# First stage of an image layer: where mean and variance are summed, where the norm is applied, and who computes a third conv tap

## The chip, the cores and the metric

The kernel runs on one core of a Trainium2 chip. Its engines are TensorE (PE, weight loads PEld), VectorE (DVE), ScalarE (ACT), GpSimd (POOL) and SyncE (SP, which issues DMAs). Each works through its own list of instructions in order; they meet at semaphores. The metric is the time of one execution on the device, in microseconds. The kernel before takes 4902.97 us (median of 3 runs).

## What is computed

The input is x of 8 images, 256 channels, 64 x 64 positions. The layer norms x over its channels, sends it through a deformable convolution, adds the result to x, and then through a routed feed-forward part. The change touches only what comes first:

```python
m = mean(x, axis=1); s = var(x, axis=1)          # over the 256 channels
xn = (x - m) / sqrt(s + 1e-6)
v  = xn (as positions x channels) @ vp_w.T + vp_b
om_in = xn                         # the conv works on the normed image
dw = depthwise 3x3 conv of om_in + dw_b
om = dw @ om_w.T + om_b            # offsets and masks of 8 groups x 9 points
...                                # v sampled at the offsets, weighted by the masks
```

## The kernel before

`conv_features` is the first stage. A chunk is 512 positions of one image (8 chunks an image, 64 in all); a tile is 128 positions (4 a chunk). Every engine runs the same sequence of steps, written by hand: `stream` calls `step(i, e, s)` for each, and `stage(i, e, s, lag)` says which chunk an engine has in which stage of a software pipeline. The lags are LOAD -2, NORM -1, VALUE 0, DIAG 7, CONV 8, OFFSETS 9, WEIGHTS 10, SUMS 11, SPLIT 12, LOWEST 13. So the first image runs through LOAD, NORM and VALUE alone; from the second image on, a step also has the conv of the chunk that came eight steps before, and what follows it. At the end five steps and more run without new chunks.

The instructions of a step that matter here, by their lines before:
- NORM: TensorE sums the channels with a matrix of 1/256 (L377, into psM), VectorE subtracts the mean from X in place (L498), ScalarE squares it (L290).
- VALUE: TensorE sums the squares (L364), ScalarE takes the root (L255, STD), VectorE the reciprocal (L489, RSTD). TensorE multiplies X with the value weights (L370, four tiles into psVal), VectorE scales and adds the bias (L451, VS), SP stores VS. TensorE turns the tiles (L396, into psVal again, or psK in the first image), and ScalarE writes them into XL, scaled by RSTD (L283).
- DIAG and CONV: a 3x3 depthwise conv of the chunk. Two taps are TensorE's (L404, diagonal matrices, into psF); the other seven are VectorE's, one instruction for each tap and half of the channels (L442, adding into psF; the last pair writes F). `u` counts these fourteen.
- OFFSETS: TensorE (L350, L354) in two parts, ScalarE copies them out (L248).
- WEIGHTS and SUMS: five ScalarE instructions (L263 to L268, TENT), VectorE's product MTX (L477), GpSimd's products (L320, and three RM at L327), and eight additions into K on VectorE (L466).
- SPLIT and LOWEST: K is turned on TensorE (L385), split into three bfloat16 parts on ScalarE (L274, L293), VectorE (L505, KS) and GpSimd (L314).

VectorE's list mixes these: after the last five convs comes one addition each, then L498, three more additions, L505, L476, L477. VS and reciprocal stand between earlier convs.

Of the kernel before, what the change touches and what calls it, by code (L numbers as in the profile page):

```python
# [35 lines left out]
def conv_features(nc, x, dw_w, dw_b, om_w, om_b, vp_w, vp_b, ident_d, mean_d,  # L36
# [3 lines left out]

    B, C, HW = x.shape
# [15 lines left out]
    PE_TAPS = (0, 1)  # L57
    DVE_TAPS = tuple(t for t in range(9) if t not in PE_TAPS)
    DWN = KC * len(DVE_TAPS)
    with ExitStack() as ctx:  # L60
# [24 lines left out]
        SQ = sb("SQ", [P, KC, N])  # L85
# [17 lines left out]
        psM = ps("psM", [P, N])  # L103
        psV = psM[:, :NT]
        psVal = ps("psVal", [P, NT, C])
# [6 lines left out]
        mean_done, sub_done, sq_done, var_done = sem("mean_done"), sem("sub_done"), sem("sq_done"), sem("var_done")  # L112
        std_done, rstd_done = sem("std_done"), sem("rstd_done")
# [12 lines left out]
        LOAD, NORM, VALUE, DIAG, CONV = -2, -1, 0, NCH - 1, NCH  # L126
# [28 lines left out]
        def turned_into(i):  # L155
            return psK[:].rearrange("p h (t c) -> p (h t) c", c=C) if isinstance(i, int) and i == 0 else psVal[:]
# [11 lines left out]
        @block.sync  # L168
        def _(sp):
            sp.wait_ge(zeroed, 1)  # L170
            loads = [(ident[:], ident_d), (mean_w[:], mean_d),
                     (dw_sb[:], dw_w.rearrange("(h p) t -> p h t", p=P)), (dwb_sb[:], dw_b),
                     (om_sb[:], om_w.rearrange("(h p) o -> p h o", p=P)),
                     (vp_sb[:], vp_w.rearrange("(h p) o -> p h o", p=P)),
                     (omb_sb[0:1], om_b.partition_broadcast(1)), (omb_sb[32:33], om_b.partition_broadcast(1)),
                     (vpb_bc[:], vp_b.partition_broadcast(P))]
            for dst, src in loads:
                sp.dma_start(dst, src).then_inc(const_in, 16)

            def step(i, e, s):  # L180
                for n, c, q, par in stage(i, e, s, LOWEST):
                    sp.wait_ge(ks_ready, q + 1)
                    sp.dma_start(taps_t[n, :, :, N * c:N * (c + 1)].rearrange("r p w -> p r w"),
                                 KB[:, c % 2].rearrange("p r h w -> p (r h) w")).then_inc(ks_st[c % 2], 16)
                for n, c, q, par in stage(i, e, s, VALUE):
                    sp.wait_ge(v_ready, q + 1)
                    for r in range(2):
                        y = HALO + RC * c + r
                        sp.dma_start(
                            v_pad[n, y:y + 2 * NT - 1:2, HALO:HALO + W, :].rearrange("t w c -> w t c"),  # L190
                            VS[W * r:W * (r + 1), c % 2]).then_inc(v_st[c % 2], 16)
                for n, c, q, par in stage(i, e, s, OFFSETS):
                    sp.wait_ge(om_out, 2 * q + 2)
                    sp.dma_start(om_raw[n, NT * c:NT * (c + 1)].rearrange("t p o -> p t o"), OMS[:, c % 2]) \
                        .then_inc(om_st[c % 2], 16)
                for n, c, q, par in stage(i, e, s, LOAD):
                    reach(sp, turned, q - 1)
                    sp.dma_start(X[:, c % 2], x[n, :, N * c:N * (c + 1)].rearrange("(h p) w -> p h w", p=P)) \
                        .then_inc(x_in[c % 2], 16)

            stream(sp, step)
            for k in range(2):
                sp.wait_ge(v_st[k], 16 * B * NCH)
                sp.wait_ge(ks_st[k], 8 * B * NCH)
                sp.wait_ge(om_st[k], 8 * B * NCH)

        @block.scalar
        def _(act):
# [42 lines left out]
            def step(i, e, s):  # L251
                for n, c, q, par in stage(i, e, s, VALUE):
                    act.wait_ge(var_done, q + 1)
                    reach(act, rstd_done, q)
                    nc.scalar.activation(STD[:], psV, ACT.Sqrt, bias=eps[:]).then_inc(std_done, 1)  # L255
                    fill(n, c)
# [14 lines left out]
                for n, c, q, par in stage(i, e, s, SPLIT):  # L271
                    act.wait_ge(tr_mm, q + 1)
                    reach(act, ks_st[c % 2], stores(n, c, 16))
                    nc.scalar.activation(by_place(KB[:, c % 2, 0]), in_rows(psK[:]), ACT.Copy).then_inc(ks_high, 1)  # L274
                offsets(i, e, s, 1)
                for n, c, q, par in stage(i, e, s, VALUE):
                    act.wait_ge(turned, q + 1)
                    act.wait_ge(rstd_done, q + 1)
                    if not isinstance(n, int) or n >= 2:
                        act.wait_ge(dw_step, (n - 1) * (NCH * DWN))  # L280
                    for t in range(NT):
                        dst = XL[:, par, t % KC, 1:1 + H, 1:1 + W].rearrange("p y (k m) -> p y k m", m=XM)
                        last = nc.scalar.activation(dst[:, :, :, LR * c + t // KC],  # L283
                                                    turned_into(i)[:, t].rearrange("p (y k) -> p y k", y=H), ACT.Copy,
                                                    scale=RSTD[:, c % 2, t:t + 1])
# [50 lines left out]
        def _(pe):  # L336
            pe.wait_ge(zeroed, ZEROS)
            pe.wait_ge(const_in, CONSTS)
            pe.wait_ge(prep, 1)
# [3 lines left out]
            pe.wait_ge(prep, 6)  # L343

# [14 lines left out]
            def step(i, e, s):  # L359
                for n, c, q, par in stage(i, e, s, VALUE):  # L360
                    pe.wait_ge(sq_done, q + 1)
                    for t in range(NT):
                        for h in range(KC):
                            last = nc.tensor.matmul(psV[:, t:t + 1], SQ[:, h, P * t:P * (t + 1)], mean_w[:, 0:1],  # L364
                                                    start=(h == 0), stop=(h == KC - 1))
                    last.then_inc(var_done, 1)
                    reach(pe, v_ready if isinstance(q, int) and q <= NCH else xl_done, q)
                    for t in range(NT):
                        for h in range(KC):
                            last = nc.tensor.matmul(psVal[:, t], X[:, c % 2, h, P * t:P * (t + 1)], vp_sb[:, h],  # L370
                                                    start=(h == 0), stop=(h == KC - 1))
                    last.then_inc(v_mm, 1)
                for n, c, q, par in stage(i, e, s, NORM):
                    pe.wait_ge(x_in[c % 2], stores(n, c, 16) + 16)
                    reach(pe, std_done, q)
                    for h in range(KC):
                        last = nc.tensor.matmul(psM[:], mean_w[:], X[:, c % 2, h], start=(h == 0), stop=(h == KC - 1))  # L377
                    last.then_inc(mean_done, 1)
                offsets(i, e, s, 0)
                for n, c, q, par in stage(i, e, s, SPLIT):  # L380
# [8 lines left out]
                offsets(i, e, s, 1)  # L389
                for n, c, q, par in stage(i, e, s, VALUE):  # L390
                    pe.wait_ge(v_ready, q + 1)
                    if isinstance(i, int) and i == 0:
                        reach(pe, xl_done, q)
                    for t in range(NT):
                        for h in range(KC):
                            last = nc.tensor.transpose(turned_into(i)[:, t, P * h:P * (h + 1)],  # L396
                                                       X[:, c % 2, h, P * t:P * (t + 1)], ident[:])
                    last.then_inc(turned, 1)
                for n, c, q, par in stage(i, e, s, DIAG):
# [13 lines left out]
        def _(dve):  # L413
            dve.wait_ge(zeroed, ZEROS)
            dve.wait_ge(const_in, CONSTS)
            for h in range(KC):
# [28 lines left out]
            def value(i, e, s, t):  # L445
                for n, c, q, par in stage(i, e, s, VALUE):
                    if t == 0:
                        dve.wait_ge(v_mm, q + 1)
                        dve.wait_ge(rstd_done, q + 1)
                        reach(dve, v_st[c % 2], stores(n, c, 32))  # L450
                    ins = nc.vector.scalar_tensor_tensor(VS[:, c % 2, t], psVal[:, t], RSTD[:, c % 2, t:t + 1],  # L451
                                                         vpb_bc[:], ALU.mult, ALU.add)
                    if t == NT - 1:
                        ins.then_inc(v_ready, 1)
# [24 lines left out]
            def step(i, e, s):  # L479
# [3 lines left out]
                for u in range(DWN):  # L483
                    conv(i, e, s, u)
                    if u == 3:
# [8 lines left out]
                for n, c, q, par in stage(i, e, s, NORM):  # L494
                    dve.wait_ge(x_in[c % 2], stores(n, c, 16) + 16)
                    dve.wait_ge(mean_done, q + 1)
                    xs = X[:, c % 2]
                    nc.vector.tensor_tensor(xs, xs, psM[:].unsqueeze(1).broadcast_to([P, KC, N]), ALU.subtract) \  # L498
                        .then_inc(sub_done, 1)
# [1345 lines left out]
```

## Time and profile before

| | |
|---|---|
| three runs | 4894.30, 4902.97, 4904.24 us |
| the profiled execution | 4890.89 us, span 4889.3 us |
| first stage, about | 0 to 1360 us of the span |
| busy over the whole span | PE 78%, DVE 57%, ACT 44%, POOL 27% |
| granted clock of TensorE, mean over the span | 0.833 |

Times in a row of the timeline are counted from the span's start. A row gives start, duration, engine, line, operation, what it writes and reads, and the form; "x4" are four in a row, merged. In brackets stands how long the engine had been idle before, and whose signal ended that. Instructions of one engine overlap a little at their ends, so what one costs is the distance from its start to the next one's.

### The profile page before, as it was taken

To read this page: it belongs to the slowest core of one execution; us is meant where nothing else is said; L and a number is where in the kernel's file an instruction comes from. 1 tells how busy PE (TensorE), PEld (TensorE's weight loads), DVE (VectorE), ACT (ScalarE), POOL (GpSimd) and SP (SyncE) were. 2 spreads that over 40 slices of the span, in tenths; PEclk is the share of its full clock that TensorE was granted. 3 is DMA by queue.
4 is the path that set the end of the run, shared out by engine and by line. 5 is a ranking of instruction groups with operands and counts; after the bars stand their busy time and mean duration, and the time that the engine had idled before them with its cause. 6 is when DMAs were issued, how large, how long until landed. Compare 5 with 4: busy or idle time off the path is not lost. (4 is left out here: it accounts for less than half of the span.)

```text
span 4889.3 us, 96481 instructions
## 1 busy us (share of the span) xinstructions
PE 3834.9 (78%) x33202; PEld 3201.9 (65%) x33202; DVE 2765.0 (57%) x5709; ACT 2152.3 (44%) x3576; POOL 1306.8 (27%) x1237
## 2 busy tenths in 40 slices
PE   7898889897446767666677669999999999996233
PEld 5666666665234555554666669999999999996222
DVE  1799999999623333333566655555555555553222
ACT  2355555554312222221222256666666666664222
POOL 0255554555501111111455500000000000002565
PEclk7999999998668777887555589999999999997555
DMA  3455555553267888886444444443443443434777
GB/s 108 133 162 161 168 169 165 166 163 121 69 183 216 223 220 222 223 222 192 133 138 140 140 149 142 139 156 135 141 154 134 150 146 135 158 136 129 246 246 244
DMA packets 526225, 803.75 MB, mean 164 GB/s; under 512 B 48282, under 2 KB 377852, under 8 KB 520820
## 3 DMA queue, kind: packets, MB, share of 16 engines
q1 hardware_dynamic: 418244, 497.19, 33.3%
q0 software_dynamic: 54000, 171.49, 10.7%
q10 hardware_dynamic: 53696, 131.29, 8.8%
q8 instruction: 177, 2.90, 0.3%
q14 instruction: 108, 0.88, 0.1%
HBM read 502.35 MB, written 297.47 MB: 164 GB/s over the span
## 5 line engine op out<-in xcount | busy, mean ns | idle before, releaser
L1545 DVE TENSOR_TENSOR h_split<-HM,h_split 128x512 fp32r<-128x512 f32 x568 | 386.8, 691 | 481.9 <-ACT h_split L1510 481.9
L1448 PE MATMUL psY<-w_split,h_split 128*128 128x256 f32 x2272 | 633.7, 279 | 0.0
L1449 PE MATMUL psY<-w_split,h_split 128*128 128x256 f32 x2272 | 627.7, 276 | 0.0
L1450 PE MATMUL psY<-w_split,h_split 128*128 128x256 f32 x2272 | 627.5, 276 | 0.0
L1528 ACT ACTIVATE HM<-psH,b_sb 128x512 f32<-128x512 f32 x568 | 390.6, 688 | 534.5 <-PE psH L1450 534.5
L442 DVE SCALAR_TENSOR_TENSOR psF<-XL,dw_sb,psF 128x512 f32<-128x512 f32 x768 | 547.3, 747 | 15.2 <-PE psF L404 14.0
L1435 POOL DMA_DIRECT2D ye<-Y x71 | 54.1, 762 | 1565.2 <-DVE Y L1572 1520.4
L1448 PE MATMUL psH<-x_split,w_split 128*128 128x512 f32 x1136 | 442.0, 389 | 8.1 <-DVE w_split L1545 8.1
L1450 PE MATMUL psH<-x_split,w_split 128*128 128x512 f32 x1136 | 448.1, 394 | 0.0
L1449 PE MATMUL psH<-x_split,w_split 128*128 128x512 f32 x1136 | 446.1, 393 | 0.0
L798 PE MATMUL psD<-A,V 120*32 120x48 f32 (+1 forms) x11264 | 202.1, 230 | 301.5 <-DMA V<-v_pad 189.0
L1449 PEld LDWEIGHTS psY<-w_split,h_split 128*128 128x128 f32 x2272 | 426.9, 188 | 0.0
L1448 PEld LDWEIGHTS psY<-w_split,h_split 128*128 128x128 f32 x2272 | 426.7, 188 | 0.0
L1450 PEld LDWEIGHTS psY<-w_split,h_split 128*128 128x128 f32 x2272 | 426.5, 188 | 0.0
L798 PEld LDWEIGHTS psD<-A,V 120*32 120x32 f32 x11264 | 170.0, 127 | 357.1 <-issue 340.8
L404 PE MATMUL psF<-XL,dw_diag 128*128 128x512 f32 x512 | 287.8, 714 | 147.0 <-DVE F L442 140.2
L673 DVE COPY A<-psA 120x384 f32<-120x384 f32 (+2 forms) x384 | 185.0, 508 | 385.4 <-PE psA L781 380.8
L327 POOL TENSOR_TENSOR RM<-MTX,TENT 128x864 f32<-128x864 f32 (+1 forms) x192 | 372.1, 1969 | 0.0
L1694 PE MATMUL p_psT<-p_ident,YG 128*128 128x128 f32 x512 | 126.0, 427 | 280.6 <-DVEq L1738 280.6
L1510 ACT ACTIVATE h_split<-HM 128x512 fp32r<-128x512 f32 x568 | 345.5, 621 | 0.0
L1545 DVE TENSOR_TENSOR w_split<-w_sb,w_split 128x2048 fp32r<-128x2048 f32 x142 | 319.1, 2289 | 44.0 <-ACT w_split L1516 44.0
L1182 POOL DMA_INDIRECT xe<-XT,IDX x256 | 246.7, 964 | 242.2 <-ACT XT L1163 112.3
(177 smaller groups left out, 7888.8 us busy)
## 6 DMA issues: line engine op xcount, KB each, us to landing
w_sb<-in_w SPq DMA_DIRECT2D x142, 1024.0 KB, 8.1
V<-v_pad SPq DMA_DIRECT2D x704, 120.0 KB
taps_t<-KB SPq DMA_DIRECT2D x64, 768.0 KB, 3.7
KT<-taps_t ACTq DMA_DIRECT2D x144, 288.0 KB, 6.9
xe<-zero ACTq DMA_DIRECT2D x40, 1024.0 KB
p_XR<-xe SPq DMA_DIRECT2D x71, 512.0 KB, 4.6
ye<-Y POOLq DMA_DIRECT2D x71, 512.0 KB, 4.4
X<-in_x SPq DMA_DIRECT2D x64, 512.0 KB, 5.1
```

The costliest lines, as they stand in the source:

```text
L327: nc.gpsimd.tensor_tensor(RM[:, k, :, first:], mtx, ty[:, :, first:], ALU.mult).then_inc(rm_done, 1)
L404: last = nc.tensor.matmul(psF[:, h], dw_diag[:, k, h], XL[:, par, h, RC * c + t // 3:RC * c + t // 3 + RC, t % 3:t % 3 + W], start=(k == 0 ...
L442: nc.vector.scalar_tensor_tensor(out, src, dw_sb[:, h, t:t + 1], acc, ALU.mult, ALU.add) \
L673: nc.vector.tensor_copy(dst, src).then_inc(a_out[1], 1)
L798: last = nc.tensor.matmul(psD[CG * g:CG * (g + 1), r % 2, NPOS * bx:NPOS * bx + size], V[:, s % 2, k, P * h + CG * g:P * h + CG * (g + 1)] ...
L1182: pool.indirect_dma_start(out=xe, out_offset=bass.IndirectOffsetOnAxis(ap=IDX[:, c % 2, t:t + 1], axis=0), in_=XT[:, c % 2, t], in_offset= ...
L1448: nc.tensor.matmul(out, a[0], b[0], start=start, stop=False)
L1449: nc.tensor.matmul(out, a[0], b[1], start=False, stop=False)
L1450: return nc.tensor.matmul(out, a[1], b[0], start=False, stop=stop)
L1510: nc.scalar.activation(HS[:, 0, m], HM[:, m % HB], ACT.Copy).then_inc(h_high, 1)
L1528: nc.scalar.activation(HM[:, m % HB], psH[:, m % 2], ACT.Relu, bias=B1[:, s, m:m + 1]) \
L1545: return nc.vector.tensor_tensor(part, whole, high, ALU.subtract)
```

## The change

Mean and variance are taken from turned tiles. TensorE turns the four tiles of a chunk one step earlier (the stage is now called TURN, lag -1) into a tensor of their own, psX (psK for every second chunk of the first image). ScalarE sums each tile's rows with a copy that has an accumulator (SUM), VectorE makes the negative mean (NM), ScalarE squares with NM as bias and an accumulator (SSQ) and takes the root. VectorE makes the reciprocal and NB = NM x RSTD. XL is then written as RSTD x tile + NB, from the same turned tiles. X itself is no longer changed: L498, L290, L364 and L377 are gone.

The value weights are centred once, at the start: TensorE sums their channels, VectorE subtracts. So X needs no subtraction there. psVal holds two tiles instead of four, and the values come in two halves, each waiting for the VS of the half before.

A third tap is TensorE's (PE_TAPS), so VectorE has six taps, twelve convs. The reciprocal stands after the second conv, NB after the third, VS after the fourth, fifth, eighth and ninth, NM after the last but one. ScalarE writes XL ahead of the split of K; sums and squares come behind it.

```diff
-    PE_TAPS = (0, 1)
+    PE_TAPS = (0, 1, 2)
...
-        psM = ps("psM", [P, N])
-        psV = psM[:, :NT]
-        psVal = ps("psVal", [P, NT, C])
+        psX = ps("psX", [P, NT, C])
+        psVal = ps("psVal", [P, 2, C])
... ScalarE
-                for n, c, q, par in stage(i, e, s, NORM):
-                    act.wait_ge(sub_done, q + 1)
-                    reach(act, var_done, q)
-                    nc.scalar.activation(SQ[:], X[:, c % 2], ACT.Square).then_inc(sq_done, 1)
...
+                for n, c, q, par in stage(i, e, s, TURN):
+                    act.wait_ge(turned, q + 1)
+                    for t in range(NT):
+                        last = nc.scalar.activation(JUNK[:, 0, t], turned_into(n, c)[:, t], ACT.Copy, accum_out=SUM[:, t:t + 1])
+                    last.then_inc(row_sum, 1)
+                offsets(i, e, s, 1)
+                for n, c, q, par in stage(i, e, s, TURN):
+                    act.wait_ge(neg_mean, q + 1)
+                    for t in range(NT):
+                        last = nc.scalar.activation(JUNK[:, 1, t], turned_into(n, c)[:, t], ACT.Square, bias=NM[:, t:t + 1],
+                                                    accum_out=SSQ[:, t:t + 1])
+                    last.then_inc(row_ssq, 1)
+                    act.wait_ge(row_ssq, q + 1)
+                    reach(act, rstd_done, q)
+                    nc.scalar.activation(STD[:], SSQ[:], ACT.Sqrt, bias=eps[:], scale=1.0 / C).then_inc(std_done, 1)
... TensorE
+            for h in range(KC):
+                last = nc.tensor.matmul(psX[:, 0], mean_w[:], vp_sb[:, h], start=(h == 0), stop=(h == KC - 1))
+            last.then_inc(vp_mm, 1)
...
+            def value(i, e, s, r):
                 for n, c, q, par in stage(i, e, s, VALUE):
+                    reach(pe, v_ready, 2 * q + r)
+                    for t in range(2 * r, 2 * r + 2):
...
+                value(i, e, s, 0)
                 offsets(i, e, s, 0)
+                value(i, e, s, 1)
...
+                for n, c, q, par in stage(i, e, s, TURN):
+                    pe.wait_ge(x_in[c % 2], stores(n, c, 16) + 16)
+                    reach(pe, xl_done, q - 1 if isinstance(n, int) and n == 0 else q)
... VectorE
-                    if u == 3:
+                    if u == 1:
                         for n, c, q, par in stage(i, e, s, VALUE):
                             dve.wait_ge(std_done, q + 1)
                             reach(dve, xl_done, q - 1)
                             nc.vector.reciprocal(RSTD[:, c % 2], STD[:]).then_inc(rstd_done, 1)
-                    if 5 <= u < 5 + NT:
-                        value(i, e, s, u - 5)
+                    if u == 2:
+                        for n, c, q, par in stage(i, e, s, VALUE):
+                            dve.wait_ge(rstd_done, q + 1)
+                            nc.vector.tensor_tensor(NB[:, c % 2], NM[:], RSTD[:, c % 2], ALU.mult).then_inc(nb_done, 1)
+                    if u in (3, 4, 7, 8):
+                        value(i, e, s, (3, 4, 7, 8).index(u))
+                    if u == DWN - 2:
+                        for n, c, q, par in stage(i, e, s, TURN):
+                            dve.wait_ge(row_sum, q + 1)
+                            nc.vector.tensor_scalar(NM[:], SUM[:], -1.0 / C, None, ALU.mult).then_inc(neg_mean, 1)
...
-                    nc.vector.tensor_tensor(xs, xs, psM[:].unsqueeze(1).broadcast_to([P, KC, N]), ALU.subtract) \
-                        .then_inc(sub_done, 1)
```

VectorE, the end of a step in the second image, before (L442 are convs, L466 additions into K):

```order
L442 SCALAR_TENSOR_TENSOR F<-XL,dw_sb,psF 128x512
L466 TENSOR_TENSOR K<-K,RM 128x32x3x3
L498 TENSOR_TENSOR X<-X,psM 128x1024
L466 TENSOR_TENSOR K<-K,RM 128x32x3x3 x3
L505 TENSOR_TENSOR KS<-psK,KB 128x1024
```

And the part from the first addition to KS now (L455 are convs, L464 VS, L479 additions):

```order
L479 TENSOR_TENSOR K<-K,RM 128x32x3x3
L455 SCALAR_TENSOR_TENSOR psF<-XL,dw_sb,psF 128x512
L464 SCALAR_TENSOR_TENSOR VS<-psVal,RSTD,vpb_bc 128x256
L479 TENSOR_TENSOR K<-K,RM 128x32x3x3
L455 SCALAR_TENSOR_TENSOR psF<-XL,dw_sb,psF 128x512
L479 TENSOR_TENSOR K<-K,RM 128x32x3x3
L455 SCALAR_TENSOR_TENSOR F<-XL,dw_sb,psF 128x512
L512 TENSOR_SCALAR NM<-SUM 128x4
L479 TENSOR_TENSOR K<-K,RM 128x32x3x3
L455 SCALAR_TENSOR_TENSOR F<-XL,dw_sb,psF 128x512
L479 TENSOR_TENSOR K<-K,RM 128x32x3x3 x4
L520 TENSOR_TENSOR KS<-psK,KB 128x1024
```

L498 is out of this part, and one VS (the fourth) and NM are in it; the convs in it are four in both.

VectorE, the beginning of a step, before:

```order
L477 TENSOR_TENSOR MTX<-OMS,TENT 128x864
L442 SCALAR_TENSOR_TENSOR psF<-XL,dw_sb,psF 128x512 x4
L489 RECIPROCAL RSTD<-STD 128x4
L442 SCALAR_TENSOR_TENSOR psF<-XL,dw_sb,psF 128x512 x2
L451 SCALAR_TENSOR_TENSOR VS<-psVal,RSTD,vpb_bc 128x256
```

And now:

```order
L490 TENSOR_TENSOR MTX<-OMS,TENT 128x864
L455 SCALAR_TENSOR_TENSOR psF<-XL,dw_sb,psF 128x512 x2
L502 RECIPROCAL RSTD<-STD 128x4
L455 SCALAR_TENSOR_TENSOR psF<-XL,dw_sb,psF 128x512
L506 TENSOR_TENSOR p_NB<-NM,RSTD 128x4
L455 SCALAR_TENSOR_TENSOR psF<-XL,dw_sb,psF 128x512
L464 SCALAR_TENSOR_TENSOR VS<-psVal,RSTD,vpb_bc 128x256
```

Reciprocal and first VS moved forward by two convs, and NB (p_NB) stands between them.

ScalarE, the part of a step behind the five TENT instructions, before:

```order
L248 ACTIVATE OMS<-psO 128x432
L274 ACTIVATE KB<-psK 128x1024
L248 ACTIVATE OMS<-psO 128x432
L283 ACTIVATE XL<-psVal,RSTD 128x64x4 x4
L290 ACTIVATE SQ<-X 128x1024
L293 ACTIVATE KB<-KS 128x1024
L255 ACTIVATE STD<-psM,eps 128x4
```

And now:

```order
L256 ACTIVATE OMS<-psO 128x432
L282 ACTIVATE XL<-psX,p_NB,RSTD 128x64x4 x4
L290 ACTIVATE KB<-psK 128x1024
L294 ACTIVATE JUNK,SUM<-psX 128x256 x4
L256 ACTIVATE OMS<-psO 128x432
L300 ACTIVATE JUNK,SSQ<-psX,NM 128x256 x4
L305 ACTIVATE STD<-SSQ,eps 128x4
L308 ACTIVATE KB<-KS 128x1024
```

The copy of KS (L293, now L308) had one square in front of it; now four squares and the root are in front of it, and XL stands ahead of the first part of the split.

## Rows read from the trace of the kernel before

**Rows 1.** Busy time by stretch: all engines; then KS (L505) alone.

```profile
core 0: us, PE busy (x) PEld busy (x) DVE busy (x) ACT busy (x) POOL busy (x), PEclk, DMA share, GB/s
225.00:1146.00 921.00, 826.68 (x3902) 614.93 (x3903) 878.40 (x1552) 485.27 (x800) 481.87 (x300) 0.96 0.52 165
...
225.00:1146.00 921.00, 60.86 (x51) 0.96 0.52 165
```

**Rows 2.** Timeline of one step in the fifth image, all engines.

```profile
606.54 0.49 DVE L466 TENSOR_TENSOR K<-K,RM 128x288 f32<-128x288 f32 x1 [0.67 <-POOL RM L327]
...
611.13 1.21 DVE L498 TENSOR_TENSOR X<-X,psM 128x1024 f32<-128x1024 f32 x1
...
613.67 1.21 DVE L505 TENSOR_TENSOR KS<-psK,KB 128x1024 f32<-128x1024 f32 x1
...
614.87 1.05 DVE L477 TENSOR_TENSOR MTX<-OMS,TENT 128x864 f32<-128x864 f32 x1
614.92 1.06 ACT L293 ACTIVATE KB<-KS 128x1024 bf16<-128x1024 f32 x1 [1.49 <-DVE KS L505]
...
616.05 2.13 POOL L314 TENSOR_TENSOR KB<-KS,KB 128x1024 bf16<-128x1024 f32 x1 [8.65 <-ACT KB L293]
...
618.15 0.85 POOL L320 TENSOR_TENSOR K<-MTX,TENT 128x288 f32<-128x288 f32 x1
...
618.95 5.84 POOL L327 TENSOR_TENSOR RM<-MTX,TENT 128x576 f32<-128x576 f32 x3
...
624.83 0.48 DVE L466 TENSOR_TENSOR K<-K,RM 128x288 f32<-128x288 f32 x1 [0.69 <-POOL RM L327]
```

**Rows 3.** Timeline of a step near the end, without new chunks.

```profile
1180.59 1.22 DVE L505 TENSOR_TENSOR KS<-psK,KB 128x1024 f32<-128x1024 f32 x1
...
1191.76 0.48 DVE L466 TENSOR_TENSOR K<-K,RM 128x288 f32<-128x288 f32 x1 [1.66 <-POOL RM L327]
...
1197.86 1.22 DVE L505 TENSOR_TENSOR KS<-psK,KB 128x1024 f32<-128x1024 f32 x1
```

**Rows 4.** Timeline, VectorE in the step of rows 2.

```profile
615.84 2.72 DVE L442 SCALAR_TENSOR_TENSOR psF<-XL,dw_sb,psF 128x512 f32<-128x512 f32 x4
...
621.96 0.47 DVE L451 SCALAR_TENSOR_TENSOR VS<-psVal,RSTD,vpb_bc 128x256 f32<-128x256 f32 x1
...
622.35 0.73 DVE L442 SCALAR_TENSOR_TENSOR psF<-XL,dw_sb,psF 128x512 f32<-128x512 f32 x1
```

**Rows 5.** Timeline, TensorE in the step of rows 2.

```profile
609.83 3.70 PE L404 MATMUL psF<-XL,dw_diag 128*128 128x512 f32 x8 [2.31 <-DVE F L442]
...
613.48 1.95 PE L364 MATMUL psM<-mean_w,SQ 128*128 128x1 f32 x16
...
615.29 3.70 PE L370 MATMUL psVal<-vp_sb,X 128*128 128x256 f32 x16
...
618.83 1.88 PE L377 MATMUL psM<-X,mean_w 128*128 128x512 f32 x4
```

**Rows 6.** First steps: reciprocals (L489) by stretch, then timeline rows.

```profile
23.00:128.00 105.00, 1.24 (x7) 0.74 0.38 117
...
23.41 0.18 DVE L489 RECIPROCAL RSTD<-STD 128x4 f32<-128x4 f32 x1 [3.70 <-ACT STD L255]
...
35.72 5.39 PE L370 MATMUL psVal<-vp_sb,X 128*128 128x256 f32 x16
...
128.10 0.18 DVE L489 RECIPROCAL RSTD<-STD 128x4 f32<-128x4 f32 x1 [6.49 <-ACT STD L255]
...
229.84 0.17 DVE L489 RECIPROCAL RSTD<-STD 128x4 f32<-128x4 f32 x1
```

**Rows 7.** Groups of ScalarE: count, then busy us, mean ns, idle before.

```profile
L1163 ACT ACTIVATE XT<-psT,NB,RS 128x256 f32<-128x256 f32 x256 | 123.4, 562 | 258.6 <-DMA xe<-XT,IDX 221.2 <-DVE NB L1221 37.4
...
L675 ACT ACTIVATE A<-psA 120x256 f32<-120x256 f32 x64 | 22.2, 383 | 66.3 <-PE psA L781 65.5
...
L267 ACT ACTIVATION_READ_ACCUMULATOR OVER<-TENT,minus 128x1 f32 x64 | 12.1, 189 | 0.0
```

More of the change, by code:

```diff
@@ L84, in conv_features @@
         X = sb("X", [P, 2, KC, N])
-        SQ = sb("SQ", [P, KC, N])
+        JUNK = sb("JUNK", [P, 2, NT, C], BF16)
+        SUM = sb("SUM", [P, NT])
+        SSQ = sb("SSQ", [P, NT])
+        NM = sb("NM", [P, NT])
+        NB = sb("p1_NB", [P, 2, NT])
         eps = sb("eps", [P, 1])
@@ L153, in reach, with turned_into @@
                 eng.wait_ge(which, count)
-        def turned_into(i):
-            return psK[:].rearrange("p h (t c) -> p (h t) c", c=C) if isinstance(i, int) and i == 0 else psVal[:]
+        def turned_into(n, c):
+            if isinstance(n, int) and n == 0 and c % 2:
+                return psK[:].rearrange("p h (t c) -> p (h t) c", c=C)
+            return psX[:]
         def in_rows(ap):
@@ L196, in step @@
                 for n, c, q, par in stage(i, e, s, LOAD):
-                    reach(sp, turned, q - 1)
+                    reach(sp, v_mm, 2 * (q - 1))
                     sp.dma_start(X[:, c % 2], x[n, :, N * c:N * (c + 1)].rearrange("(h p) w -> p h w", p=P)) \
@@ L270, in step @@
                 offsets(i, e, s, 0)
[L271 to L275, printed above, removed]
                 for n, c, q, par in stage(i, e, s, VALUE):
-                    act.wait_ge(turned, q + 1)
-                    act.wait_ge(rstd_done, q + 1)
+                    act.wait_ge(nb_done, q + 1)
                     if not isinstance(n, int) or n >= 2:
@@ L357, in offsets, with step @@
                     last.then_inc(om_mm, 1)
-            def step(i, e, s):
+            def value(i, e, s, r):
                 for n, c, q, par in stage(i, e, s, VALUE):
-                    pe.wait_ge(sq_done, q + 1)
-                    for t in range(NT):
+                    reach(pe, v_ready, 2 * q + r)
+                    for t in range(2 * r, 2 * r + 2):
                         for h in range(KC):
[L364 to L370, printed above, removed]
+                            last = nc.tensor.matmul(psVal[:, t % 2], X[:, c % 2, h, P * t:P * (t + 1)], vp_sb[:, h],
                                                     start=(h == 0), stop=(h == KC - 1))
                     last.then_inc(v_mm, 1)
[L373 to L378, printed above, removed]
+            def step(i, e, s):
+                value(i, e, s, 0)
                 offsets(i, e, s, 0)
+                value(i, e, s, 1)
                 for n, c, q, par in stage(i, e, s, SPLIT):
@@ L415, in _ @@
             dve.wait_ge(const_in, CONSTS)
+            dve.wait_ge(vp_mm, 1)
+            for h in range(KC):
+                nc.vector.tensor_tensor(vp_sb[:, h], vp_sb[:, h], psX[:, 0], ALU.subtract).then_inc(vp_done, 1)
             for h in range(KC):
```

40 lines of the change are left out of this document (18 added, 22 removed).

## The prediction

> **What bounds the kernel now.** I read the views in this order: busy time by stretch, the timeline of one step, the same of a step without new chunks, then the stage's first image. The change touches only the first stage. It works in steps, one per chunk of 512 positions; the sums KS mark them. Fifty-one of these lie between 225.0 and 1146.0 us [rows 1], so fifty steady steps take 921 us, 18.4 each (18.3 without a few longer ones at image and loop ends).
>
> VectorE is busy for 878.4 of the 921 us [rows 1]. Read alone, that says that VectorE is the bound. The timeline of one step says otherwise. The first addition into K (L466) waits 0.7 us for GpSimd's RM in every step [rows 2], and from there a closed loop can be followed: additions from 606.54, KS at 613.67, ScalarE's copy of KS at 614.92, GpSimd's L314 at 616.05, L320 at 618.15, the three RM products from 618.95, the next step's first addition at 624.83. That is 18.29 us, the whole step. From KS to the next addition it is 11.16 us, on ScalarE and GpSimd; from the addition to KS it is 7.13 us, on VectorE.
>
> The trace holds a test of this. In the last steps no new chunk comes in: neither the subtraction L498 (which stands inside the VectorE part) nor the four VS instructions (which stand outside it) are there. If VectorE's total set the pace, some 1.1 + 1.6 us would go. The step is 17.27 us (KS at 1180.59 and 1197.86), 1.02 less, and the wait for RM grows to 1.66 us [rows 3]. So only what stands between the first addition and KS counts.
>
> **The change, part by part: the steady step.** Slots on VectorE, from start to start: a conv (L442) 0.66 us, from four in 2.72 of which the last takes 0.75; a VS 0.39, from 621.96 to 622.35 [rows 4]; a 128x4 operation at most 0.18, from seven in 1.24 [rows 6], and I take 0.09, as the next one starts before it ends. Away go two convs (1.32) and L498 (1.13 as a slot, from 611.13 on); NM and NB come. VectorE's own work falls by some 2.3 us to about 15.3.
>
> That is not what the step gives back. The four convs between first addition and KS are still four; L498 leaves that part, and the fourth VS and NM come into it. So I start from the row that has neither: 17.27 + 0.39 + 0.09 = 17.75 us, against 18.28. That is 0.53 for each of fifty steps: **26.5 us**. VectorE then waits for RM by about 2.3 us: it reaches the addition 8.8 us after KS, and RM is there after 11.16.
>
> For this the new links have to be in time. Count from the start of KS.
> - TensorE: the diagonal products of a third tap add four of 0.43 us (eight in 3.70) [rows 5], so that they take some 5.4 us from the end of the last-but-one conv, at -2.9. Away go L364 (1.95) and L377 (1.88) [rows 5]. Busy time per step was 826.7/921 x 18.28 = 16.4 us [rows 1]; it becomes 16.4 - 3.8 + 1.7 = 14.3. The products are ready at +2.5, and the conv that needs them has its slot at +2.8: hidden. If the clock fell to the lower level here they would take twice as long. The granted clock is 0.96 in these steps with a wait of 2.31 us in each [rows 1, 5]; the longest wait afterwards (from the second offsets, done at +12.4, to the last-but-one conv) is about as long, so I leave the clock.
> - Values: psVal holds two tiles only, so the second half (half of 3.70) waits for two VS. It ends at +8.5, just as the third VS has its slot at +8.4: 0.1 us, in front of a wait of 2.3.
> - ScalarE: one sum or square over 256 columns was not seen. Its nearest rows are a plain copy out of PSUM (22.2/64 = 0.35 us) and one with scale and bias tiles (123.4/256 = 0.48), plus 0.19 for reading an accumulator [rows 7]. I take 0.54 for a sum and 0.67 for a square; four are 2.2 and 2.7. XL ends at about +9, the turned tiles are there at +10.4, the sums at +13.1, and NM has its slot at +14.7. The squares end at +17.7, the root at +18.0; the copy of KS is due at +19.0. Both have a microsecond or more of slack, so this costs nothing.
>
> **The first image.** Here nothing but the new chunks runs, and each step is one chain over all engines: 128.10 - 23.41 = 104.7 us for seven reciprocals [rows 6], 14.96 a step. The chain after: reciprocal, NB and two VS 1.3; second half of the values, half of L370's 5.4 or 1.85 at full clock [rows 5, 6]: 1.85 to 2.7, up to 3.4 with the clock at its lower level throughout; turning eight tiles 1.1 to 2.0; four sums 2.2; NM with its waits 0.25; four squares 2.7; root and way back to the reciprocal 0.4. That is 9.8 to 12.3 us. Since TensorE now stands still for some 3 us in each such step, and the clock is 0.74 on average even now [rows 6], I take 11.5: 7 x 3.5 = **24.5 us**.
>
> Before the first chunk, the centring of the weights stands in a row: four products of a kind that took 1.7 to 1.8 us (four L370 of 0.4 us at the lower clock), two subtractions of about 0.4, and their waits: **+2.9 us**. Turned chunk and root need about as long as the old chain did.
>
> **The six steps between** (first convs, no RM yet) take 229.84 - 128.10 = 101.7 us [rows 6]. TensorE and VectorE follow one another there: products 5.4, then ten convs 6.6, four VS 1.6, two small ones 0.2: 13.8, with three additions 15.0; with some slow clock at first I take 14.9. Six of these are 89.5: **12 us** less (5 to 17).
>
> The last steps keep their 17.27, later stages do the same work. Sum: 2.9 - 24.5 - 12 - 26.5 = -60 us. The profiled execution took 4890.9 us around a span of 4889.3, 12 us under the median of 4903; I put the sum on the median: **4843 us**.
>
> **Rivals.**
> 1. *GpSimd keeps VectorE out (slower).* NB reads two tiles in SBUF (NM and RSTD), and its slot is at +4.25, while GpSimd runs L314, L320 and RM back to back from +2.4 to +11.1. Before, no VectorE instruction with two SBUF inputs met one of these: the additions start when RM ends, and L477 (614.87, 1.05 us) ends just before L314 at 616.05 [rows 2]. So the trace shows no price. Bounds: none, or a wait to the end of RM, 6.9 us. Up to 2.3 us are hidden by the wait for RM; at 6.9 the first addition comes 4.6 us late, a step is 22.3, and 50 x 4.0 = 200 us are lost against 33 gained at the start: about 5070. If NB gets in when L314 ends, it waits 0.3 us and nothing shows. I take that, since nothing in the trace says that it has to queue behind GpSimd's later instructions too; chance of the loss 0.07. The Trainium skill (SBUF — State Buffer, Who interferes with whom) says that a VectorE instruction with two SBUF inputs contends with a GpSimd one that reads SBUF, and that the later one is blocked until the earlier finishes; no run here shows it yet.
> 2. *ScalarE's sums are dearer (slower).* From NM over the squares (4x), root and copy of KS back to NM a loop closes: 14.2 + 4x. It passes 17.75 at x = 0.89 and the old step at x = 1.02. At 1.1 it is 18.6, 16 us lost there, and the first image gains nothing: about 4915. The rows speak for 0.5 to 0.7. Chance 0.05.
> 3. *Half of it.* The chain of the first image is held by something else (X landing late, the clock), and only the steady steps gain: about 4875. Chance 0.08.
> 4. *VectorE's total is the bound after all*, so that 15.3 counts: 50 x 3.0 = 150 us, and 33 at the start: about 4720. The last steps of rows 3 speak against it. Chance 0.02.
>
> **How the numbers follow.** The forecast has 0.78; it is likeliest, so 4843 stands. Its ends: first image 9.8 and 12.3 (-36 and -19 us), steps between -17 and -5, steady 0.45 to 0.60 (-22 and -30): 4903 - 80 = 4823 and 4903 - 43 = 4860. To take in rival 3 and the spread of the runs (about 10 us) the range is 4815 to 4875. A measurement tells 0.2%, 10 us, from no change. Faster: forecast, rivals 3 and 4, 0.88; slower: rivals 1 and 2 without their mild ends, 0.09; same 0.03.
>
> **What would show it.** Between 225 and 1100 us KS comes every 17.7 to 17.8 us and the first addition waits some 2.3 us for RM; a wait of NB, or a late copy of KS behind the root, would be rivals 1 and 2. The reciprocals of the first image come 10 to 12 us apart. The last steps must stay at 17.27; if they move, I have the loop wrong.

## The result, and the profile after

The changed kernel takes **4827.6 us** in the median of four runs (4813.4 to 4831.3), the kernel before 4898.6 (four runs, 4893.7 to 4904.2). The ratio is 0.9856, with a 95% interval of 0.9828 to 0.9885. The forecast was 4843, within 4815 to 4875. The profiled execution of the changed kernel took 4813.4 us around a span of 4811.8, the lowest of the four; the one of before has a span of 4889.3.

Busy time by stretch in the kernel after, with the columns of [rows 1]: all engines, then KS (now L520) alone, then the reciprocals (now L502) alone.

```profile
core 0: us, PE busy (x) PEld busy (x) DVE busy (x) ACT busy (x) POOL busy (x), PEclk, DMA share, GB/s
177.00:1077.00 900.00, 745.70 (x3098) 522.38 (x3097) 800.38 (x1499) 616.58 (x1550) 481.98 (x300) 0.96 0.53 169
...
177.00:1077.00 900.00, 60.74 (x50) 0.96 0.53 169
...
24.00:90.00 66.00, 1.25 (x7) 0.84 0.55 175
```

Against [rows 1], fifty steps take 900.7 us (first KS at 176.8, fifty-first at 1077.5) instead of 920.9. VectorE's busy time fell by 78 us in this stretch, yet only 20 came back: it is not the bound. Against [rows 6], seven steps of the first image take 66.3 us instead of 104.7. The last step of the stage, marked by the last GpSimd product from KS (L329, before L314), ends at 1290.5 instead of 1357.9: 67.4 us of the gain lie in the first stage. The 10 us that the span gains beyond them lie in stages whose code is the same, and the runs of this kernel lie as far apart.

A steady step of the kernel after, timeline of all engines, to be held against [rows 2].

```profile
539.86 1.22 DVE L520 TENSOR_TENSOR KS<-psK,KB 128x1024 f32<-128x1024 f32 x1
541.11 1.06 ACT L308 ACTIVATE KB<-KS 128x1024 bf16<-128x1024 f32 x1 [1.83 <-DVE KS L520]
542.24 2.14 POOL L329 TENSOR_TENSOR KB<-KS,KB 128x1024 bf16<-128x1024 f32 x1 [7.41 <-ACT KB L308]
...
544.06 0.34 DVE L506 TENSOR_TENSOR p_NB<-NM,RSTD 128x4 f32<-128x4 f32 x1
...
545.14 5.83 POOL L342 TENSOR_TENSOR RM<-MTX,TENT 128x576 f32<-128x576 f32 x3
...
551.01 0.48 DVE L479 TENSOR_TENSOR K<-K,RM 128x288 f32<-128x288 f32 x1 [1.93 <-POOL RM L342]
...
554.68 5.42 PE L414 MATMUL psF<-XL,dw_diag 128*128 128x512 f32 x12 [2.72 <-DVE F L455]
...
556.70 0.30 ACT L305 ACTIVATE STD<-SSQ,eps 128x4 f32<-128x4 f32 x1
...
557.58 1.21 DVE L520 TENSOR_TENSOR KS<-psK,KB 128x1024 f32<-128x1024 f32 x1
```

The loop of [rows 2] is still there. From KS to the next first addition it takes 11.15 us (539.86 to 551.01; before 11.16), on ScalarE and GpSimd. From the addition to KS it takes 6.57 us (before 7.13), on VectorE. VectorE now waits 1.93 us for RM instead of 0.67. Twenty-nine of the fifty steps are like this one, 17.75 us on average.

Eighteen more take 17.99. One of them, timeline of the kernel after:

```profile
572.40 7.12 PE L414 MATMUL psF<-XL,dw_diag 128*128 128x512 f32 x12 [2.73 <-DVE F L455]
...
575.30 1.22 DVE L520 TENSOR_TENSOR KS<-psK,KB 128x1024 f32<-128x1024 f32 x1
...
579.56 0.76 DVE L455 SCALAR_TENSOR_TENSOR psF<-XL,dw_sb,psF 128x512 f32<-128x512 f32 x1 [1.34 <-PE psF L414]
...
580.59 5.80 POOL L342 TENSOR_TENSOR RM<-MTX,TENT 128x576 f32<-128x576 f32 x3
580.94 1.18 DVE L506 TENSOR_TENSOR p_NB<-NM,RSTD 128x4 f32<-128x4 f32 x1
...
586.72 0.47 DVE L479 TENSOR_TENSOR K<-K,RM 128x288 f32<-128x288 f32 x1
...
593.29 1.22 DVE L520 TENSOR_TENSOR KS<-psK,KB 128x1024 f32<-128x1024 f32 x1
```

The same twelve diagonal products take 7.12 us instead of 5.42, since the granted clock is at its lower level (1.2 GHz) for part of them. The conv that needs them waits 1.34 us. So NB, three places later on VectorE, no longer meets the end of L329 but the first RM product, and takes 1.18 us instead of 0.34. VectorE reaches the addition without any wait, 11.42 us after KS instead of 11.15. That is the 0.27 us of these steps: the conv's 1.34 and NB's further 0.84 are together some 0.25 more than the 1.93 us that VectorE has to spare.

The other three steps take 20.1, 21.8 and 20.1. Two of them are the same thing, larger. The clock stays at its lower level twice as long, and the timeline of the first shows:

```profile
352.43 8.48 PE L414 MATMUL psF<-XL,dw_diag 128*128 128x512 f32 x12 [2.73 <-DVE F L455]
...
362.34 1.93 DVE L506 TENSOR_TENSOR p_NB<-NM,RSTD 128x4 f32<-128x4 f32 x1
```

Two convs wait for these products, 0.38 and 2.24 us, NB then takes 1.93, and the addition comes 13.54 us after KS. Only the step of 21.8 stands at a loop end: VectorE branches back at 518.0, and then VectorE and ScalarE stand still for 2.6 and 2.4 us without waiting for any engine. The kernel before has one at its loop end as well (21.6), and two of 19.7, in which the products of two steps in a row ran slowly.

The first image, timeline of the kernel after:

```profile
35.20 0.18 DVE L502 RECIPROCAL RSTD<-STD 128x4 f32<-128x4 f32 x1 [2.33 <-ACT STD L305]
...
36.41 2.48 PE L383 MATMUL psVal<-vp_sb,X 128*128 128x256 f32 x8 [3.62 <-DVE VS L464]
38.69 1.91 PE L405 MATMUL psX<-p_ident,X 128*128 128x128 f32 x8
...
40.64 0.38 ACT L294 ACTIVATE JUNK<-psX 128x256 bf16<-128x256 f32 x1 [2.58 <-PE psX L405]
...
42.24 0.17 DVE L512 TENSOR_SCALAR NM<-SUM 128x4 f32<-128x4 f32 x1 [2.43 <-ACT JUNK L294]
42.44 0.47 ACT L300 ACTIVATE JUNK<-psX,NM 128x256 bf16<-128x256 f32 x1 [0.24 <-DVE NM L512]
...
44.41 0.30 ACT L305 ACTIVATE STD<-SSQ,eps 128x4 f32<-128x4 f32 x1
...
44.74 0.18 DVE L502 RECIPROCAL RSTD<-STD 128x4 f32<-128x4 f32 x1 [2.33 <-ACT STD L305]
```

This is one chain, and its pieces add up to the step shown: reciprocal to values 1.21, values 2.28, turning 1.95, sums up to NM 1.60, to the first square 0.20, squares up to the root 1.97, root to reciprocal 0.33, together 9.54 us. The seven steps take 8.2 to 10.9 us, 9.47 in the mean.

### The profile page after: what moved, and what is told of

The parts are those of the page before. It is cut to its first block and busy times, and to the rows that moved or that the text cites. A ratio compares the mean times of both kernels' runs of the same rounds, so it can differ in the third digit from the quotient of the medians.

```text
span 4811.8 us, 95186 instructions
## 1 busy us (share of the span) xinstructions
PE 3700.8 (77%) x32182; PEld 3065.2 (64%) x32182; DVE 2663.0 (55%) x5647; ACT 2328.0 (48%) x4538; POOL 1306.9 (27%) x1237
## 5 line engine op out<-in xcount | busy, mean ns | idle before, releaser
L414 PE MATMUL psF<-XL,dw_diag 128*128 128x512 f32 x768 | 399.5, 676 | 139.6 <-DVE F L455 139.6
L455 DVE SCALAR_TENSOR_TENSOR psF<-XL,dw_sb,psF 128x512 f32<-128x512 f32 x640 | 460.0, 745 | 60.6 <-PE psF L414 58.0
L414 PEld LDWEIGHTS psF<-XL,dw_diag 128*128 128x128 f32 x768 | 160.6, 216 | 346.3 <-issue 274.7
```

Source lines behind the costliest of these rows:

```text
L414: last = nc.tensor.matmul(psF[:, h], dw_diag[:, k, h], XL[:, par, h, RC * c + t // 3:RC * c + t // 3 + RC, t % 3:t % 3 + W], start=(k == 0 ...
L455: nc.vector.scalar_tensor_tensor(out, src, dw_sb[:, h, t:t + 1], acc, ALU.mult, ALU.add) \
```

## The experiments

The theory: in the steady steps a closed loop over VectorE, ScalarE and GpSimd sets the pace, and of VectorE only what stands between the first addition and KS counts. The main rival: VectorE's total counts. Beside them stand the questions what NB costs beside GpSimd, and what ScalarE's sums cost. Each kernel's time is set against the kernel before on the same chip; there were two such chips.

**The fourth VS out of the loop part** (kernel after, the last two VS both ahead of the first addition).

```diff
-                    if u in (3, 4, 7, 8):
-                        value(i, e, s, (3, 4, 7, 8).index(u))
+                    if u in (3, 4):
+                        value(i, e, s, u - 3)
+                    if u == 7:
+                        value(i, e, s, 2)
+                        value(i, e, s, 3)
```

> The changed kernel with one edit: the fourth VS stands right behind the third, ahead of the first addition into K; nothing is left out, VectorE has the same work. Theory (the loop from the first addition over KS and GpSimd back sets the step): the part from first addition to KS loses one VS slot of 0.39 us, so KS comes every 17.34 us instead of 17.73, and the wait of the first addition for RM shrinks by as much; 50 steady steps give 15 to 20 us, a ratio of about 0.996 to the changed kernel, 0.982 to the kernel before. Rival (VectorE's total work sets the step): no change, 17.73. Steps in which TensorE's clock falls may stay near 17.9, as VectorE reaches the first addition late there.

Measured: 4803.3 us in the median against 4890.9 for the kernel before, ratio 0.9805 (0.9779 to 0.9830). Timeline of one step:

```profile
370.56 1.22 DVE L523 TENSOR_TENSOR KS<-psK,KB 128x1024 f32<-128x1024 f32 x1
...
381.71 0.48 DVE L479 TENSOR_TENSOR K<-K,RM 128x288 f32<-128x288 f32 x1 [1.54 <-POOL RM L342]
...
387.90 1.22 DVE L523 TENSOR_TENSOR KS<-psK,KB 128x1024 f32<-128x1024 f32 x1
```

The step is 17.34 us: 11.15 to the addition, 6.19 from there to KS. VectorE does exactly the same work as in the kernel after; 0.39 us of it changed place, the wait for RM shrank by 0.39 (1.93 to 1.54), and the step by 0.38. With VectorE's total as the bound nothing would have moved. Fifty steps take 875.7 us, 25.0 less than in the kernel after and more than the 15 to 20 expected. Thirty-eight of them are like this one; twelve, behind slow products, still take 17.98, as was allowed for. Steps of 20 us and more are absent from this trace, which is where the gain beyond the loop's 0.38 a step comes from; why they are absent I did not follow.

**The change with two taps on TensorE** (kernel after).

```diff
-    PE_TAPS = (0, 1, 2)
+    PE_TAPS = (0, 1)
```

> The changed kernel with the third tap given back to VectorE (two taps on TensorE, fourteen convs on VectorE). Theory of the loop: with fourteen convs all four VS stand ahead of the first addition, so the loop has 17.27 + 0.07 = 17.34 us, and VectorE's 16.6 us of work still fit in: the steady step gets shorter by 0.4 us although VectorE has 1.3 us more to do, and the four products less let TensorE's clock falls cost less, so that no step comes at 18.0. The first image stays as it is (9.5 us a step). Rival (VectorE's total work): the step gets longer by 1.3 us, to about 19, +65 us in all.

Measured: 4803.2 us against 4890.9, ratio 0.9822 (0.9799 to 0.9846). Timeline:

```profile
256.29 0.48 DVE L479 TENSOR_TENSOR K<-K,RM 128x288 f32<-128x288 f32 x1 [0.23 <-POOL RM L342]
...
262.47 1.22 DVE L520 TENSOR_TENSOR KS<-psK,KB 128x1024 f32<-128x1024 f32 x1
...
273.64 0.47 DVE L479 TENSOR_TENSOR K<-K,RM 128x288 f32<-128x288 f32 x1 [0.23 <-POOL RM L342]
```

VectorE has two convs more to do, 1.32 us a step. The wait for RM takes them in, and the usual step is 17.34 (fifty take 880.0), shorter than with three taps, because with fourteen convs the order puts the fourth VS ahead of the first addition: of 1.93 us of wait 1.32 go to the convs and 0.39 to the VS, and 0.23 are left. So the third tap on TensorE brought nothing to the steady step, and its place in the order cost 0.39 us. Eight of the fifty steps take 18.6 to 18.7 us; that was not expected. In the one at 331.8 the second half of the values runs at the lower clock (3.56 us instead of 1.99), and the VS behind it waits 1.67 us for psVal. With only 0.23 us of slack at the addition, that shows.

**The third tap alone** (kernel before).

```diff
-    PE_TAPS = (0, 1)
+    PE_TAPS = (0, 1, 2)
```

> The kernel before with the third tap on TensorE and nothing else changed. Theory of the loop: L498 stays between first addition and KS, and one VS (the fourth) comes into that part as the additions move up by two convs; 18.28 + 0.39 = 18.67 us a step, and TensorE's list grows to 18.1 us of work, so that it may set the step: 18.7 to 19.3, 20 to 50 us slower than before in all. The first image stays at 15 us a step. Rival (VectorE's total work): 1.3 us less a step, about 65 us faster than before.

Measured: 4939.3 us against 4890.9, ratio 1.0088 (1.0069 to 1.0107): slower. VectorE in one step, timeline:

```profile
364.62 1.22 DVE L505 TENSOR_TENSOR KS<-psK,KB 128x1024 f32<-128x1024 f32 x1
...
375.76 0.49 DVE L466 TENSOR_TENSOR K<-K,RM 128x288 f32<-128x288 f32 x1 [1.63 <-POOL RM L327]
376.15 0.76 DVE L442 SCALAR_TENSOR_TENSOR psF<-XL,dw_sb,psF 128x512 f32<-128x512 f32 x1
376.81 0.49 DVE L451 SCALAR_TENSOR_TENSOR VS<-psVal,RSTD,vpb_bc 128x256 f32<-128x256 f32 x1
...
380.72 1.23 DVE L498 TENSOR_TENSOR X<-X,psM 128x1024 f32<-128x1024 f32 x1
...
383.29 1.21 DVE L505 TENSOR_TENSOR KS<-psK,KB 128x1024 f32<-128x1024 f32 x1
```

The loop again: 11.14 us to the addition, then 7.53 instead of 7.13, because the fourth VS (376.81) now stands behind the first addition. The step is 18.66, in 47 of fifty, and VectorE idles in it. TensorE, which might have set the step, did not. That accounts for 17 us in the fifty steps, and the first stage as a whole ends 26 us later than before. The profiled execution is 54 us longer; the other 28 lie in later stages whose code is the same, and I did not find their cause.

**NB put among the RM products** (kernel after, three convs later, with the first VS waiting for the reciprocal itself).

```diff
+                        dve.wait_ge(rstd_done, q + 1)
...
-                    if u == 2:
+                    if u == 5:
```

> The changed kernel with NB moved from behind the third conv to behind the sixth, where GpSimd's RM products run (one wait for the reciprocal more at the first VS; nothing left out). Theory (an instruction of VectorE with two SBUF inputs waits for the end of the GpSimd instruction that runs, and for that alone): NB takes 0.3 to 2.2 us in every step with RM, never more than one RM product, and the step stays within 0.1 us of 17.73 where VectorE has time to lose, above it where TensorE's clock falls. Rival (it waits for the whole row of RM products): NB takes about 4 us and the first addition comes late, a step of 20 us or more. Rival two (no contention): 0.16 us everywhere.

Measured: 4803.4 us in one execution, against a median of 4890.9 for before. Timeline:

```profile
357.95 5.80 POOL L342 TENSOR_TENSOR RM<-MTX,TENT 128x576 f32<-128x576 f32 x3
359.65 1.98 DVE L507 TENSOR_TENSOR p_NB<-NM,RSTD 128x4 f32<-128x4 f32 x1
...
363.79 0.48 DVE L480 TENSOR_TENSOR K<-K,RM 128x288 f32<-128x288 f32 x1 [0.45 <-POOL RM L342]
```

NB now takes 1.1 to 2.0 us in every step, where the first image, in which GpSimd does nothing, shows 0.16. In the single records of this step the second RM product ends at 361.61 and NB at 361.62. It got in after the one product that ran, not after the next one, which followed at once. The wait for RM, now 0.45 us, hides it, and 45 of fifty steps stay at 17.7 to 17.8. (In four, of 18.2, NM waits some 0.4 us for the sums; one takes 20.0.) In this run the falls of the clock come mostly in other work of TensorE (offsets and turning), and the twelve products take 5.3 to 5.9 us. NB on an RM product alone makes no step of 18.0.

**NB ahead of GpSimd's work** (kernel after; reciprocal in front of KS, NB right behind it).

```diff
-                    if u == 1:
-                        for n, c, q, par in stage(i, e, s, VALUE):
...
-                            nc.vector.reciprocal(RSTD[:, c % 2], STD[:]).then_inc(rstd_done, 1)
...
+                for n, c, q, par in stage(i, e, s, TURN):
+                    dve.wait_ge(rstd_done, q + 1)
+                    nc.vector.tensor_tensor(NB[:, c % 2], NM[:], RSTD[:, c % 2], ALU.mult).then_inc(nb_done, 1)
```

> The changed kernel with reciprocal and NB moved from the first convs of a step to the end of the step before: the reciprocal right ahead of KS, NB right behind it, where GpSimd reads nothing; nothing left out. Theory (NB's wait for GpSimd makes the steps of 18.0 us, together with a fall of TensorE's clock): NB takes 0.16 us in every step, no step comes at 18.0, and since the reciprocal now stands between the additions and KS, all come at 17.75 to 17.85; in all the same within 5 us. Rival (the longer steps come from TensorE's clock alone, by the late diagonal products): they stay, 18.0 in two of five.

Measured: 4812.3 us in one execution, against a median of 4889.0 for before. Timeline:

```profile
351.61 1.19 DVE L515 TENSOR_TENSOR KS<-psK,KB 128x1024 f32<-128x1024 f32 x1
...
352.72 0.15 DVE L519 TENSOR_TENSOR p_NB<-NM,RSTD 128x4 f32<-128x4 f32 x1
...
362.73 0.48 DVE L479 TENSOR_TENSOR K<-K,RM 128x288 f32<-128x288 f32 x1 [1.03 <-POOL RM L342]
```

NB is back at 0.15 us. The products ahead of this step ran in part at the lower clock (6.96 us), the conv was late, and yet the addition still waits for RM. Late products alone are mostly hidden too: of 22 slow groups in these fifty steps, 18 cost nothing. Behind the other four the steps take 18.1 to 18.3, and in three of these the products took 8.3 us or more. The usual step is 17.79, some 0.06 more than the same steps in the kernel after, as the reciprocal now stands in the loop part (6.66 us instead of 6.57). So the 18.0 steps of the kernel after need both, as this and the run above show: late products, and an NB that then falls on an RM product.

**Four sums more on ScalarE** (kernel after; they go to a tile that nobody reads).

```diff
...
+                    for t in range(NT):
+                        last = nc.scalar.activation(JUNK[:, 2, t], turned_into(n, c)[:, t], ACT.Copy, accum_out=SUM2[:, t:t + 1])
```

> The changed kernel with the four sums of a chunk taken twice (the second time into a tile that nobody reads): four ScalarE operations of 0.36 us more in each step. Theory: in the first image ScalarE's sums lie on the one chain, so its steps get longer by 1.4 us (9.5 to 10.9, about 10 us in seven); in the steady steps they have over 2 us until NM, and the distance of KS stays at 17.7 and 18.0. Rival (ScalarE has become a bound of the steady step): 1.4 us more there too, 70 us in all.

Measured: 4851.9 us in one execution, against a median of 4889.0 for before. The step of the first image grew by 2.37 us (9.47 to 11.84), more than expected. The sums themselves are 1.45 of it, eight starting 0.36 us apart. The rest is TensorE: the granted clock of these steps is 0.78 instead of 0.84, and the first half of the values takes 3.49 us where the step above had 2.48. In the steady stretch 34 of 50 steps keep 17.7 to 17.8, as expected, but 15 take 18.9 and one 20.7, which was not: there the rival is right. Timeline of one of them, whose products ran late as above:

```profile
354.14 0.38 ACT L295 ACTIVATE JUNK<-psX 128x256 bf16<-128x256 f32 x1
...
357.19 0.17 DVE L515 TENSOR_SCALAR NM<-SUM 128x4 f32<-128x4 f32 x1 [0.82 <-ACT JUNK L297]
357.29 0.48 DVE L482 TENSOR_TENSOR K<-K,RM 128x288 f32<-128x288 f32 x1
```

Turned tiles and offsets come late, eight sums end late, and NM, which stands between two additions, waits 0.82 us for them in the loop. In the kernel after the four sums end early enough; NM shows no wait in the steady stretch.

**Three more convs and the fourth VS ahead of the additions** (kernel after; a version built from the finding: what stands behind the first addition counts, so put the least there).

```diff
-                    if u in (3, 4, 7, 8):
-                        value(i, e, s, (3, 4, 7, 8).index(u))
...
+                    if u in (8, 9):
+                        value(i, e, s, u - 6)
+                    if u >= DWN - 2:
+                        add(i, e, s, u - (DWN - 2))
+                add(i, e, s, 2)
...
-                for m in range(5, 8):
+                for m in range(3, 8):
```

> The changed kernel with three of the four convs and the fourth VS moved ahead of the first addition (convs one to eleven, then additions with one conv between; NM behind the third addition); same work. Theory of the loop: from first addition to KS it is 0.39 + 0.66 + six additions in a row at 0.50 + 0.43 = 4.5 us, with 11.16 through GpSimd 15.65; VectorE reaches the first addition 11.4 us after KS, a little late, so 15.9 us a step, 16.2 on average with clock falls: 90 us less than the changed kernel, ratio to the kernel before 0.967. Rival (with the loop cut, TensorE's chain of values, turning, offsets and diagonal products sets the step): 17 us or more.

Measured: 4709.0 us against 4889.0, ratio 0.9625 (0.9596 to 0.9655), better than both kernels. VectorE in one step, timeline:

```profile
302.12 1.22 DVE L522 TENSOR_TENSOR KS<-psK,KB 128x1024 f32<-128x1024 f32 x1
...
313.42 0.47 DVE L479 TENSOR_TENSOR K<-K,RM 128x288 f32<-128x288 f32 x1
313.81 0.74 DVE L455 SCALAR_TENSOR_TENSOR F<-XL,dw_sb,psF 128x512 f32<-128x512 f32 x1
...
317.93 1.22 DVE L522 TENSOR_TENSOR KS<-psK,KB 128x1024 f32<-128x1024 f32 x1
```

One conv and NM are left between the first addition and the last: 4.51 us instead of 6.57. The addition no longer waits for anything, and the step is 15.81 in 34 of fifty; 15 take 16.3 to 17.0 and one 21.2. Fifty steps take 805.8 us, of which VectorE, with the instructions of the kernel after, is busy for 785.1. In the usual step it never waits: there its total is the bound. The loop is close behind, since the steps without new chunks, where the addition does wait for RM, take 15.6 to 15.7.

**Both together** (the version above, with the reciprocal ahead of KS and NB behind it, as in the experiment on NB).

> As convs_first, with reciprocal and NB at the end of the step as in nb_early. Theory: VectorE reaches the first addition at 11.1 us, as RM ends; the reciprocal waits for the root until about 15.7 us after the KS before: 15.8 us a step, NB 0.16 us, 5 to 15 us less than convs_first in all. Rival: the wait for the root, now on the path to KS, makes it slower than convs_first.

Measured: 4708.8 us against 4889.0, ratio 0.9632 (0.9603 to 0.9660). The fifty steps take 799.3 us, 6.5 less than without, as expected. The medians of the whole do not differ (4709.0 and 4708.8).

## Why the prediction was right, step by step

- **The loop, not VectorE's total** (rival 4 falls). The path from KS to the first addition is 11.1 to 11.2 us in the kernel after, with two taps, with the third tap alone and with the VS moved; only the part behind the addition differs (6.57, 6.18, 7.53, 6.19), and the step follows it. The rule was read from [rows 3], the steps without new chunks. These still take 17.25 to 17.31 after the change (one 17.63). The wait for RM was forecast at some 2.3 us and is 1.93: NB's slot of 0.26 us, taken as 0.09, is about half of that.
- **The steady step**: 17.27 + 0.39 + 0.09 = 17.75 was forecast and 17.75 measured, in 29 steps of 50. The fifty gave 20.2 us, not 26.5. Eighteen steps 0.24 longer are 4.3 us; the three longest grew by 1.0 in all where 1.6 was to be gained, 2.6 us; and the ordinary steps of before were 18.30, not 18.28, which gives 0.8 back.
- **The step that failed here is "I leave the clock"**. The products were rightly said to be hidden at full clock (5.42 us, ready before their conv), and to take longer at the lower level. The clock itself hardly changed: its mean is 0.96 in both stretches, with 19 falls in the fifty steps before (65 us together) and 22 after (81 us). But [rows 5] shows a group of products at full clock, and the kernel before had slow ones too. Its timeline:

```profile
533.43 5.40 PE L404 MATMUL psF<-XL,dw_diag 128*128 128x512 f32 x8 [2.30 <-DVE F L442]
```

  In 18 of its fifty steps the eight products took some 5.4 us instead of 3.70, and all but the two steps of 19.7 stayed at 18.3 all the same. Twelve products took 6.8 to 7.1 us, twice 8.5, which is past the slot of their conv, and in these twenty steps NB slid onto an RM product. The two effects had been weighed apart; the price came from their meeting.
- **Rival 1 (GpSimd keeps VectorE out)** came in the mild form that was taken. NB has its slot at +4.20 after KS, takes 0.34 us and ends at 544.40, where L329 ends at 544.38. It waits for the one instruction that runs, not for those behind it: 0.32 to 0.35 or 1.1 to 2.1 us, never 6.9. This agrees with the Trainium skill (SBUF — State Buffer, Who interferes with whom), by which a VectorE instruction with two SBUF inputs and a GpSimd one that reads SBUF contend, and the later is blocked until the earlier finishes. The runs add that further GpSimd instructions in the queue do not keep it out.
- **ScalarE's sums** (rival 2 falls) were sized too dear: 0.54 and 0.67 us were taken, and 0.36 and 0.45 are the distances from start to start in the first image. Groups of ScalarE in the stage after:

```profile
L300 ACT ACTIVATE JUNK<-psX,NM 128x256 bf16<-128x256 f32 x236 | 108.8, 473 | 71.6 <-DVE NM L512 71.6
L294 ACT ACTIVATE JUNK<-psX 128x256 bf16<-128x256 f32 x236 | 87.0, 390 | 19.9 <-PE psX L405 19.9
...
L294 ACT ACTIVATION_READ_ACCUMULATOR JUNK<-psX 128x1 f32 x236 | 51.0, 216 | 0.0
```

  A sum lasts 0.39 us and its accumulator's read 0.22. The forecast added the read of [rows 7]; the timeline shows that the next activation starts while the read still runs, so the read adds next to nothing.
- **The first image**: 24.5 us forecast, 38.4 measured (7 times 14.96 less 9.47). This is the largest error: 14 us more were gained than forecast. The sums up to NM and the squares up to the root came to 3.6 us where 4.9 were taken, which is 1.3 us a step, 9 us of the 14. The rest goes with the clock: I chose 11.5 near the dear end of 9.8 to 12.3 because TensorE stands still more, but the granted clock rose from 0.74 [rows 6] to 0.84, and in the step shown values and turning stayed at 2.28 and 1.95. Rival 3, by which this part gains nothing, falls.
- **Ahead of the first chunk**: +2.9 forecast, +0.9 measured (first reciprocal at 24.35 instead of 23.41). The centring did push the setup back, its last step starting at 16.23 instead of 13.88. But from the start of the chunk's first TensorE work to its reciprocal it is 7.4 us instead of 8.8. "About as long as the old chain" was the wrong step.
- **The six steps between**: 12 us forecast, 101.7 less 89.7 = 12.0 measured.

Together: +0.9 - 38.4 - 12.0 - 20.2, and some 2 us given back around the first KS and in the last steps, are some -68 us; the stage shows -67.4, the medians -71. The forecast was -60. It was too dear by 2 us in the setup and by 14 in the first image, and too cheap by 6 in the steady steps. These errors partly offset each other, so that the sum came nearer than its parts is luck.

## What to carry to other kernels

When engines hand work round in a circle, measure the circle from one event to its next occurrence, and split it at each engine: an instruction costs time only if it stands in the part of its engine that lies on the circle. A stretch in which some of the work is absent tests this before anything is changed. Then look at the order before the amount: taking 1.3 us of convs off VectorE made the step longer (18.66 instead of 18.3 us), because it moved a 0.4 us instruction into the circle, and moving instructions out of it, with none removed, took some 2.3% more off the kernel (0.9625 against 0.9856).

## What the runs showed of the hardware that was not expected

- A VectorE product of 128x4 elements with both inputs in SBUF takes 0.16 us alone and up to 2.06 beside GpSimd products; it ends with the GpSimd instruction that was running, 0.02 us behind it in all 53 steps of the kernel after that have such a meeting (544.40 and 544.38, 582.12 and 582.11), and in the run with NB among the RM products likewise (361.62 and 361.61).
- The granted clock can fall in steps that look busy: mean 0.96 in the kernels before and after, with 19 and 22 falls in fifty steps; 0.91 with two taps, with 49; only three with the third tap alone. In the kernels before, after and with the third tap alone, every group of diagonal products that ran slowly came behind a wait of TensorE of 2.3 to 2.9 us, and none behind a wait of about 1 us or less did (0.8 before, 0.7 after, 1.0 with the third tap alone). Yet of two waits of 2.72 and 2.73 us in the kernel after, the first was followed by products at full clock and the second by a fall. What decides between those is open.
- With two taps the lower clock stretched the eight products from 3.70 [rows 5] to some 5.4 us in about four steps of five, and all but two of these steps stayed at 17.3 to 17.4. Where the products ran at full clock instead and the values behind them slowly, as in the step at 331.8, the step was long. What a lower clock costs depends on the slack behind the work that it falls on.
